# A decoder layer on one core: scores ahead of rotary turns on VectorE, expert splits moved from GpSimd, moments taken a step early

### What does this kernel compute?

```python
# attention: scores from rotated Q and K, causal mask, softmax
Q = einsum('btc,ncd->btnd', x, W_Q) + b_Q      # K, V alike
Q = _apply_rope(Q, cos, sin); K = _apply_rope(K, cos, sin)
scores = einsum('bqnd,bknd->bnqk', Q, K) / sqrt(d_head)
probs = softmax(where(causal, scores, -inf)); z = einsum('bnqk,bknd->bqnd', probs, V)
out = einsum('bqnd,ndm->bqm', z, W_O) + b_O
# cross stage: causal convolution with filter k, 16 filters x 8 ranks
kv = vr[:, :, :, None, :] * x2r[:, :, None, :, :]
y = irfft(rfft(kv, n=512) * k_f, n=512)[..., :L] + kv * skip
out = einsum('bhijl,bhil->bhjl', y, x1r)
# experts
topk_w, topk_idx = top_k(softmax(x @ gate_w.T), 4); topk_w /= topk_w.sum(-1)
shared = (silu(x @ Gs.T) * (x @ Us.T)) @ Ds.T * sigmoid(x @ shared_gate_vec.T)
sparse = sum over e of (silu(x @ G[e].T) * (x @ U[e].T)) @ D[e].T * combine[e]
# the layer
x = x + attn(layernorm(x)); x = x + cross(layernorm(x)); x = x + ffn(layernorm(x))
```

### Which lines change?

- VectorE, attention step: the masking and the maxima of the scores of pair s-1 stand ahead of the turns of pair s instead of behind them; the cross stage's skip products (step 3) and the second pair of filters (steps 4 and on) move behind the scores. The reciprocal of total m comes right after the turns of half m.
- ScalarE: the exponentials of pair s-1 are taken at the end of step s, instead of in step s+1. In the first drain step the square root comes ahead of the copies.
- GpSimd: the first head's probabilities are normalised between the two rotations instead of behind both.
- Norms: token_stats is split into token_moments (up to the reciprocal) and token_roots; moments are taken early in steps 1 and 2, the rest and the normalisation at the step's end. The normalisation for the next group moves from step 7 to step 1 (group 0 keeps step 7).
- The low halves of the first 8 experts' weights are formed by VectorE instead of GpSimd: four during the second shared block, the others two to a unit of the third.
- GpSimd scatters group 2 in parts of 4, 6 and 6 instead of 8 and 8, the first after filter 8.
- The first two slots are transposed and split ahead of the last shared_down of the third block; the wait for acc_added moves into slot_down.

```diff
@@ -837,6 +837,8 @@
                     pe.wait_ge(ey_taken, s - 1)
+                else:
+                    pe.wait_ge(acc_added, GB * 3)
                 o = banks[6 + s % 2][:, 0:D]
@@ -912,18 +914,14 @@
                 unit(2, i)
-            shared_down(2, SCH - 1)
-
             pe.wait_ge(table_ready, 1)
             pe.wait_ge(spread_taken, 1)
-            pe.wait_ge(hm_done, SCH * 3)
-            pe.wait_ge(acc_added, GB * 3)
-            pe.wait_ge(gue_hi_done, EXPERTS)
-            pe.wait_ge(gue_lo_early, EARLY)
-            pe.wait_ge(gue_lo_done, EXPERTS - EARLY)
-            pe.wait_ge(down_loaded, 3 * 16)
             slot_transpose(0)
             slot_transpose(1)
+            shared_down(2, SCH - 1)
+            pe.wait_ge(gue_hi_done, EXPERTS)
+            pe.wait_ge(gue_lo_done, EXPERTS)
+            pe.wait_ge(down_loaded, 3 * 16)
             experts = [slot_expert(0), None, None, None]
@@ -1011,7 +1009,7 @@
                 def exps(h):
-                    act.wait_ge(max_ready, s * 2 - 4 + h + 1)
+                    act.wait_ge(max_ready, s * 2 - 2 + h + 1)
                     for b in range(GB):
@@ -1027,18 +1025,16 @@
                                        v_bank[half][:].rearrange("p (b n) -> p b n", b=2)).then_inc(v_taken, 1)
-                    if half == 0 and live(2):
-                        exps(0)
                 if p == 0 and live(0):
...
                         nc.scalar.copy(xt_hi[:, c, :], proj[c][:]).then_inc(xt_hi_done, 1)
-                if live(2):
-                    exps(1)
                 if first and p < PAIRS - 1:
...
                 beside_first(g, p, live)
+                if p == 1 and g == GROUPS:
+                    root((g - 2) * GB, (g - 1) * GB)
                 if live(2):
@@ -1052,9 +1048,12 @@
                             nc.scalar.copy(z_t[h][:], zt_bank[:].rearrange("p (b n) -> p b n", b=GB)).then_inc(zt_taken, 1)
+                if live(1):
+                    exps(0)
+                    exps(1)
                 if p == 3 and g > 1 and live(0):
                     route_exp(g - 2)
-                if p == 1 and g > 1:
+                if p == 1 and 1 < g < GROUPS:
                     root((g - 2) * GB, (g - 1) * GB)
@@ -1131,7 +1130,6 @@
 
-            act.wait_ge(hm_used, SCH * 3)
             slot_high(0)
@@ -1166,7 +1164,7 @@
                         pool_rot(m, s)
-                    if m == 1 and live(1):
+                    if m == 0 and live(1):
 
@@ -1240,13 +1238,11 @@
                 cross_kv(last, f)
+                if f == 8:
+                    scatter(2, 0, 4)
                 if f == 11:
-                    scatter(2, 0, 8)
-            scatter(2, 8, GB * TOPK)
-            for e in range(EARLY):
-                pool.wait_ge(gue_hi_done, e + 1)
-                nc.gpsimd.tensor_tensor(gue_lo[:, e], gue_raw[:, e], gue_hi[:, e].bitcast(F32),
-                                        ALU.subtract).then_inc(gue_lo_early, 1)
+                    scatter(2, 4, 10)
+            scatter(2, 10, GB * TOPK)
             scatter(last, 0, GB * TOPK)
@@ -1262,12 +1258,16 @@
 
-            def token_stats(lo, hi, early=0):
+            def token_stats(lo, hi):
+                token_moments(lo, hi)
+                token_roots(lo, hi)
+
+            def token_moments(lo, hi):
                 k = rounds[0]
...
                 done = counts[0]
-                for b in range(max(lo, early), hi):
+                for b in range(lo, hi):
                     if k < 2:
@@ -1277,10 +1277,14 @@
                 dve.wait_ge(stats_done, counts[0])
-                r, v, n = rstd[:, lo:hi], var[:, lo:hi], newton[:, lo:hi]
+                v, n = var[:, lo:hi], newton[:, lo:hi]
                 nc.vector.tensor_scalar(v, mv[:, lo:hi, 1], EPS, None, ALU.add).then_inc(var_ready, 1)
...
                 nc.vector.reciprocal(n, v).then_inc(var_ready, 1)
+
+            def token_roots(lo, hi):
+                k = rounds[0] - 1
+                r, v, n = rstd[:, lo:hi], var[:, lo:hi], newton[:, lo:hi]
                 dve.wait_ge(rstd_ready, k + 1)
@@ -1316,17 +1320,30 @@
                         split_lo(1)
+                if p == (1 if g else PAIRS - 1) and g < GROUPS - 1:
+
+                    dve.wait_ge(xt_ready, g * 2 + 2)
+                    for b in range(GB):
+                        normalise(xhat[:, b, :], (g + 1) * GB + b, xhat_ready)
                 beside(g, p, live)
...
                     split_lo(2 * p + 3)
-                if p == PAIRS - 1 and g < GROUPS - 1:
-
-                    dve.wait_ge(xt_ready, g * 2 + 2)
-                    for b in range(GB):
-                        normalise(xhat[:, b, :], (g + 1) * GB + b, xhat_ready)
+                if live(1):
+                    for h in range(2):
+                        dve.wait_ge(s_ready, s * 2 - 2 + h + 1)
+                        nc.vector.scalar_tensor_tensor(
+                            prob[h][:], score[h][:].rearrange("p (b t) -> p b t", b=GB), SCALE,
+                            mask[:].unsqueeze(1).to_broadcast([128, GB, SEQ]), ALU.mult, ALU.add).then_inc(s_taken, 1)
+                        dve.wait_ge(s_taken, s * 2 - 2 + h + 1)
+                        nc.vector.tensor_reduce(negmax[:, h, :], prob[h][:], AX.X, ALU.max, negate=True).then_inc(max_ready, 1)
+                beside_scored(g, p, live)
+                def totals(h):
+                    dve.wait_ge(exp_done, s * 2 - 2 + h + 1)
+                    nc.vector.reciprocal(rtotal[:, h, :], total[:, h, :]).then_inc(rtotal_ready, 1)
+
                 for m in range(2):
@@ -1341,18 +1358,8 @@
                             last.then_inc(qk_used, 1)
-                if live(1):
-                    for h in range(2):
-                        dve.wait_ge(s_ready, s * 2 - 2 + h + 1)
-                        nc.vector.scalar_tensor_tensor(
-                            prob[h][:], score[h][:].rearrange("p (b t) -> p b t", b=GB), SCALE,
-                            mask[:].unsqueeze(1).to_broadcast([128, GB, SEQ]), ALU.mult, ALU.add).then_inc(s_taken, 1)
-                        dve.wait_ge(s_taken, s * 2 - 2 + h + 1)
-                        nc.vector.tensor_reduce(negmax[:, h, :], prob[h][:], AX.X, ALU.max, negate=True).then_inc(max_ready, 1)
-                def totals(h):
-                    dve.wait_ge(exp_done, s * 2 - 2 + h + 1)
-                    nc.vector.reciprocal(rtotal[:, h, :], total[:, h, :]).then_inc(rtotal_ready, 1)
-
+                    if live(1):
+                        totals(m)
                 for m in range(2):
@@ -1361,23 +1368,24 @@
                                                 ALU.subtract).then_inc(rot_dve, 1)
-                    if m == 0 and live(1):
-                        totals(0)
                     if live(0):
...
                 if live(1):
-                    totals(1)
                     dve.wait_ge(rtotal_ready, s * 2)
...
                                             ALU.mult).then_inc(prob_ready[1], 1)
+                if p == 1 and g > 1 and live(0):
+                    tokens_normal(g - 2)
+                if p == 2 and g > 0 and live(0):
+                    cross_head(g - 1)
                 if first and p == 1:
...
             def cross_head(h):
-                token_stats(h * GB, (h + 1) * GB)
+                token_roots(h * GB, (h + 1) * GB)
                 if h:
@@ -1548,7 +1556,7 @@
             def tokens_normal(g):
-                token_stats(g * GB, (g + 1) * GB)
+                token_roots(g * GB, (g + 1) * GB)
                 if g:
@@ -1574,7 +1582,7 @@
                     if p == 1:
-                        tokens_normal(h - 1)
+                        token_moments((h - 1) * GB, h * GB)
                     if p == 2:
@@ -1586,6 +1594,7 @@
                 if g == GROUPS and p == 1:
+                    token_moments(2 * GB, 3 * GB)
                     tokens_normal(2)
@@ -1603,16 +1612,23 @@
                     dve.wait_ge(acc_taken, 2 * g)
-                    cross_head(h)
-                if p == 3:
-                    cross_skip(h, 0, pt_bank)
-                    cross_skip(h, 1, banks[1])
+                    token_moments(h * GB, (h + 1) * GB)
                 if p >= 4:
...
                     cross_sum(h, f + 1)
+
+            def beside_scored(g, p, live):
+                h = g - 1
+                if h < 0 or not live(0):
+                    return
+                if p == 3:
+                    cross_skip(h, 0, pt_bank)
+                    cross_skip(h, 1, banks[1])
+                if p >= 4:
+                    f = 4 * (p - 4)
                     cross_mult(h, f + 2, pt_bank)
@@ -1629,6 +1645,7 @@
             dve.wait_ge(acc_taken, 2 * GROUPS)
+            token_moments(last * GB, BATCH)
             cross_head(last)
@@ -1656,12 +1673,15 @@
             dve.wait_ge(back_added, 2 * GROUPS)
+            token_moments(last * GB, BATCH)
             tokens_normal(last)
...
             shared_mult(1, 3)
```

(14 more changed lines are left out.)

### Where does the old version spend its time?

One profiled execution on the slowest core, in us unless ns is written; L12 is line 12 of the kernel. 1 busy time (PEld: TensorE's weight loads), 2 busy tenths in 40 slices (PEclk: granted clock), 3 DMA queues, 4 the chain that ended last, 5 costly groups with the idle time before them and its releaser, 6 DMA issues.

```text
span 1080.7 us, 17522 instructions
## 1 busy us (share of the span) xinstructions
PE 980.1 (91%) x5621; PEld 863.6 (80%) x5621; DVE 814.1 (75%) x1624; ACT 376.5 (35%) x1077; POOL 468.6 (43%) x396
## 2 busy tenths in 40 slices
PE   3789999989998989999898999978969899999985
PEld 2678888878887878888787888867858799999974
DVE  4867878778886787987788998856677566666649
ACT  2054544432332334222254322351225144444420
POOL 1422534246542334666442657614664244444420
PEclk9989999989999989999999999999989999999998
DMA  8758958986512113202331220115141234444446
GB/s 307 277 227 313 360 204 334 412 311 224 199 59 118 59 59 100 96 21 100 137 112 65 79 75 26 65 59 214 41 196 46 71 116 120 120 120 120 120 172 257
DMA packets 50489, 165.02 MB, mean 153 GB/s; under 512 B 6529, under 2 KB 19457, under 8 KB 49377
## 3 DMA queue, kind: packets, MB, share of 16 engines
q1 hardware_dynamic: 43536, 144.88, 36.6%
q0 software_dynamic: 6864, 19.01, 4.9%
HBM read 84.77 MB, written 79.10 MB: 152 GB/s over the span
## 4 chain that ended last, share of the span: by engine, by line
PE 60%; DVE 24%; issue 6%; POOL 4%; DMA 3%; ACT 2%; SPq 0%; DVEq 0%; POOLq 0%; ACTq 0%
PE bank L470 7%; PE bank L472 7%; PE bank L471 7%; PE bank L550 6%; DVE turn L1339 5%; PE bank L726 5%; PE bank L703 4%; DVE rot L1367 4%; DVE rot L1362 3%; PE bank L841 3%; PE bank L843 3%; PE bank L804 2%; PE bank L536 2%; DVE x L1742 2%; DVE prob L1347 2%
## 5 line engine op out<-in xcount | busy, mean ns | idle before, releaser
L1188 POOL TENSOR_TENSOR rot<-turn 64x512 f32<-64x512 f32 x64 | 83.7, 1308 | 272.6 <-DVE turn L1339 248.3
L1339 DVE SCALAR_TENSOR_TENSOR turn<-bank,bqk,trig 128x1024 f32<-128x1024 f32 x128 | 160.0, 1279 | 49.4 <-PE bank L472 41.1
L1255 POOL DMA_INDIRECT picks<-ysb,pick_at x79 | 76.5, 968 | 118.7 <-DVE ysb L1704 114.5
L1028 ACT COPY v<-bank 128x512 f32<-128x512 f32 x64 | 36.7, 575 | 255.3 <-PE bank L472 255.3
L470 PE MATMUL bank<-xt_hi,w_hi 128*128 128x512 f32 x256 | 108.5, 424 | 17.6 <-DVE turn L1339 13.4
L703 PE MATMUL bank<-wo,z_t 128*128 128x256 f32 x512 | 116.6, 381 | 0.7 <-ACT z_t L1054 0.7
L1221 POOL TENSOR_TENSOR kv<-c_t,v_t 128x512 f32<-128x512 f32 x64 | 72.8, 1151 | 84.8 <-PE bank L590 47.4
L703 PEld LDWEIGHTS bank<-wo,z_t 128*128 128x128 f32 x512 | 95.7, 192 | 12.8 <-ACT z_t L1054 0.9
L1016 ACT ACTIVATE prob<-prob,negmax 128x128 f32<-128x128 f32 x256 | 99.5, 391 | 16.6 <-DVE negmax L1351 16.6
L471 PE MATMUL bank<-xt_lo,w_hi 128*128 128x512 f32 x256 | 102.1, 399 | 0.0
L472 PE MATMUL bank<-xt_hi,w_lo 128*128 128x512 f32 x256 | 102.0, 398 | 0.0
(11 more groups left out here) (194 smaller groups left out, 2427.8 us busy)
## 6 DMA issues: line engine op xcount, KB each, us to landing
xs<-zeros SPq DMA_DIRECT2D x12, 3696.0 KB, 16.7
w_hi<-w_dram SPq DMA_DIRECT2D x24, 768.0 KB, 4.3
w_lo<-w_dram SPq DMA_DIRECT2D x24, 768.0 KB, 6.2
xe<-xs SPq DMA_DIRECT2D x79, 132.0 KB, 2.1
yk<-picks SPq DMA_DIRECT2D x16, 512.0 KB, 7.5
raw<-in_wqkv SPq DMA_DIRECT2D x16, 384.0 KB, 4.3
w_dram<-w_hi SPq DMA_DIRECT2D x8, 768.0 KB, 5.8
w_dram<-w_lo SPq DMA_DIRECT2D x8, 768.0 KB, 7.3
```

What stands on the lines that cost most here:

```text
L1188: nc.gpsimd.tensor_tensor(rot[m][0][0:64, :], turn[m][0][0:64, :], turn[m][3][0:64, :], ALU.subtract).then_inc(rot_pool, 1)
L1255: nc.gpsimd.indirect_dma_start(picks_dram, bass.IndirectOffsetOnAxis(ap=pick_at[:, s:s + 1], axis=0), ysb[s % YBUFS][:], None).then_inc(y_ ...
L1339: last = nc.vector.scalar_tensor_tensor(turn_all[m][:, 2 * i:2 * i + 2, :], qk_bank[2 * m + i][:].unsqueeze(1).to_broadcast([128, 2, GT]), ...
```

### How long did it take before?

| | |
|---|---|
| median of 3 runs | 1083.01 us (1081.42 to 1083.63) |
| profiled execution, time / span | 1082.52 us / 1080.7 us |
| granted TensorE clock, mean | 0.971 of full |
| TensorE (PE) busy | 980.1 us, 91% |
| VectorE (DVE) busy | 814.1 us, 75% |
| GpSimd (POOL) busy | 468.6 us, 43% |
| ScalarE (ACT) busy | 376.5 us, 35% |

### What was expected?

TensorE, busy for 91% of the span, was taken to bound the kernel. Attention 22, last norm 3 and first slots 1, less 1 for the splits, made 25 us, so 1058 us, range 1043 to 1072 us; faster 0.91.

### Did it help?

Faster: a run takes 2.7% less time than it did.

The kernel took 1053.54 us (median, 1052.85 to 1054.06) against 1082.22 us for the kernel before: ratio 0.9728, 95% interval 0.9691 to 0.9764. 28.7 us went, where 25 us were forecast; they did not go, however, where the forecast had them.

The account below looks back on a forecast made before the run.

Parts of the forecast that it names:

- Attention, forecast at 22 us: Attention steps: with scores ahead of the turns, early moments and later roots, about 22 of TensorE's 36.8 us of waits return.
- The waits named: TensorE's attention waits: VectorE's turns 13.4 us, rotated halves 10.4 us, weighed probabilities from GpSimd and VectorE 8.1 and 4.9 us.
- the most to be won: Whole kernel: reordering other engines can return at most what TensorE waits for them, 36.8 us in the attention steps.
- The norm after the last attention step: After the last attention step TensorE waits 4.5 us for this norm; losing its round trip to ScalarE returns 3 us.
- 17.5 us of root waits: VectorE's stalls for square roots, said to push its turns back; early moments and later roots should remove most.
- The expert splits, charged 1 us: Eight splits come to VectorE at 0.88 us each, 7 us, mostly while it waits for TensorE; charged 1 us.
- The strongest way to the other side: Attention: VectorE still behind, every turn late; the 13.4 us wait doubles or more, splits cost 7 us; about 1092 us.
- The earlier turn of the first slots: First slots: their earlier turns return about 1 us.

### Why was the prediction right in its total and wrong in its terms?

**The main cause of the outcome.** The kernel fell by 28.7 us, 1082.22 to 1053.54 us, by two things. (1) In attention 15.1 us, as a kernel with the attention order put back and all else kept took 1068.61 us: VectorE handles the scores while TensorE projects, and no longer stands in front of them waiting for ScalarE's square root. Neither of these alone gave anything. (2) Between attention and the slots about 13 us. GpSimd no longer runs eight splits of 1.7 us beside VectorE's last norms (8.9 us: 1062.42 us with the splits put back), and its scatters land before those norms need them (4.3 us: 1057.81 us with the scatters put back). These two were not put back together, so that they add is not shown; but the kernel with attention put back was still 12.6 us faster than the kernel before, which took 1081.20 us beside it.

**Attention, forecast at 22 us of TensorE's 36.8 us of waits.** The waits named were the right ones: those for turns, rotations and probabilities fell by 28 us. The step that failed was to count them as time won. The norms were moved to the end of steps 1 and 2 and the skip product behind the scores of step 3, and TensorE waits 17.3 us more for what they write (13.1 us for the normalised rows, 4.2 us for the skip product). The prediction also held that the most to be won is what TensorE waits for. Over the whole span TensorE was idle for 19.4 us less, but also busy for 10.2 us less with the same matmuls, at a mean granted clock of 0.980 instead of 0.971; 8.6 and 7.8 us of these fell up to the last score, at 0.98 in both. The sum had no term for shorter matmul time, and no run shows what shortened it in attention. By the run with attention put back, 15.1 us were won.

**The two parts of the attention change were summed as if independent.** They are not. With the scores ahead of the turns but the norms in one piece at their old place the kernel took 1070.02 us; with the norms moved but the scores behind the turns, 1077.81 us; with neither, 1068.61 us; with both, 1053.54 us. Behind the first number stands the root. With the scores ahead of the turns, everything VectorE does early in a step also delays the scores and the turns; VectorE waited 17.5 us for ScalarE's root, which stood behind copies that need TensorE's matmuls of the same step, and TensorE then waited 24.6 us for turns. With the norms left there and only the roots taken earlier on ScalarE, that wait fell to 3.3 us and the time to 1051.52 us. So the norms' work ahead of the scores costs nothing on balance, although TensorE then waits 19.5 us for ScalarE's copies of the probabilities, behind the early root; the round trip inside the norm is what costs. Behind the second number stands, as the waits suggest, the length of VectorE's step: with the scores behind the turns, the norms at the step's end come later still, and TensorE waited 24.7 us for the normalised rows xn and xh (14.8 and 9.9) instead of 13.1 us. No run separates this further.

**The norm after the last attention step, forecast at 3 us.** Nothing was won. (Its wait for the root, 5.5 us, was also in the 17.5 us of root waits that the prediction put down to the attention steps; up to the last score these were 12.0 us.) TensorE's wait of 4.5 us for its normalised rows xh went, but it waits 2.4 us for a copy of probabilities behind the earlier root and 3.0 us for the tokens' low halves behind the shared expert's split; from the last score to the first shared down product it took 31.0 us before and 31.6 us after.

**The expert splits, charged 1 us; they returned 8.9 us.** This was the largest miss, and it had the wrong sign. The split was priced by what VectorE pays (0.88 us each), and what GpSimd's split did to VectorE was left out. In the trace before, each normalisation took 1.6 us beside the splits and takes 0.35 us without; TensorE stood 8.6 us for the product behind them, a wait that the sum did not contain. The scatters, worth 4.3 us, were not in the sum either. The Trainium skill, "SBUF — State Buffer", section "Who interferes with whom", says that VectorE and GpSimd share a pair of ports under an exclusive lock, that a VectorE instruction with two SBUF inputs contends for it with a GpSimd instruction that reads SBUF, and that one in a two-port mode does too, the later of the two being blocked until the other is done. The trace with the splits put back agrees: corrections of 128x4 elements from SBUF took 1.6 us each, one split's length, instead of 0.16 us, while the product hs, one of whose inputs lies in PSUM, took 0.68 us beside the splits and without them.

**The strongest way to the other side, that scores ahead of the turns make every turn late (1092 us), did not come.** TensorE's wait for turns fell from 13.4 to 4.0 us. Its 1092 us is also less than its own terms make: 13.4 us more and 7 us for the splits on 1083 us are 1103 us, less whatever is won elsewhere, which was given no number. The mechanism exists all the same: with the norms, and the wait for the root, put back ahead of the scores, TensorE's wait for turns rose to 28.6 us over the whole span.

**The earlier turn of the first slots, forecast at 1 us.** TensorE's waits at the change to the slots fell from 2.9 us (2.0 and 0.9) to 0.3 us. This part was not run by itself.

So attention with its drain was forecast at 25 us and gave 15.1 us, the stretch behind it at nothing (1 us gained, 1 us paid) and gave about 13 us. The two errors nearly cancelled, and the total was 4 us off: that it came out so near was luck.

### What carries over to other kernels?

Look for a wait on another engine inside the in-order program of a busy one: here a square root stood behind copies that need this step's matmuls, and moving the root alone was worth 18.5 us. That gave as much as splitting the norm in two and moving its second part to the step's end. Before pricing work moved off GpSimd, look in the timeline for VectorE operations that take several times their usual time beside it, and for what TensorE waits behind them; that is what the move can return. And when two reorderings touch one engine's step, time each alone: here one was worth nothing, the other cost 9 us, and both together gained 15 us.

### What was not expected of the hardware?

VectorE's and GpSimd's rotations, both 64x512 with two inputs in SBUF, take longer where they meet. In the kernel before, the median of one of VectorE's two groups is 685 ns; after, both are above 1600 ns. Of VectorE's 128 rotations 41 overlapped one of GpSimd's by more than 0.1 us before, and 106 after; those that met no operation of GpSimd at all (18 and 6) took 0.69 us at most (ns min/median/max; before, then after):

```profile
L1362 DVE TENSOR_TENSOR rot<-turn x64: 686/1415/1648, 29.7 to 701.0; 64x512 f32<-64x512 f32 x64
L1367 DVE TENSOR_TENSOR rot<-turn x64: 684/685/2733, 30.6 to 702.5; 64x512 f32<-64x512 f32 x64
...
L1188 POOL TENSOR_TENSOR rot<-turn x64: 1264/1284/1602, 27.4 to 696.9; 64x512 f32<-64x512 f32 x64
```

```profile
L1369 DVE TENSOR_TENSOR rot<-turn x64: 686/1606/1779, 30.5 to 683.1; 64x512 f32<-64x512 f32 x64
L1372 DVE TENSOR_TENSOR rot<-turn x64: 684/1642/1661, 31.5 to 684.8; 64x512 f32<-64x512 f32 x64
...
L1186 POOL TENSOR_TENSOR rot<-turn x64: 1257/1589/1814, 28.3 to 682.6; 64x512 f32<-64x512 f32 x64
```

VectorE spends 40 us more on rotations and GpSimd 19 us more, and the kernel is faster all the same. With the scores put back behind the turns they took 131 and 167 us again. How much of the attention gain this takes back was not measured.
